# A two-layer transformer block on one core: the row-tiled TensorE blocks of a step are put together, with other PSUM banks and other orders on all engines

## The chip, the core and the metric

The kernel runs on one core of a Trainium2 chip. The core has five engines that work at the same time: TensorE (PE in the profile; PEld are its weight loads), VectorE (DVE), ScalarE (ACT), GpSimd (POOL) and SyncE (SP), each with a list of instructions of its own, and they wait for each other by semaphores. The metric is the time of one execution on the device in microseconds (us); lower is better.

## The reference, cut to what matters

The input x is 16 sequences of 128 tokens with 128 features. First comes a gated cross-attention to a context of 120 rows, then two layers of the following on the result:

```python
for l in range(2):
    h = shift_token(x)                       # half of the features come from the token before
    q, k, v = split(h @ wqkv[l], 3)          # 8 heads of 64
    q, k = rotary_xpos(l2norm(q) * qs, l2norm(k) * ks)
    o = softmax(mask(8 * q @ k.T)) @ v       # window: the last 64 tokens
    x = x + o @ wo[l]
    h = layernorm(shift_token(x)) * lg + lb
    a, g = split(h @ w1[l] + b1[l], 2)       # 341 hidden features
    x = x + (a * gelu(g)) @ w2[l] + b2[l]
return x_in + tanh(gate) * x
```

All arithmetic is in float32.

## The kernel before, in words

An item is one sequence in one layer: 32 items, 16 of each layer. Every engine walks through steps n (`pipeline`), and in step n it works on several items at once, each at another stage: `at(d)` is item n + d, so `at(5)` is an item that begins and `at(0)` one that ends. The order of the calls in an engine's `step` is the order of its instructions; nothing is reordered by a planner at run time. What ties the engines together are the waits inside the called functions.

The stages of an item m, with the engine of each:

- `project_q`, `project_k`, `project_v` (TensorE): one product of 512 columns each, into one PSUM bank.
- `squares` (ScalarE) squares q (s = 0) and k (s = 1); `turns` (VectorE) multiplies q or k by the cosine and sine tables, two instructions each; `squared` (VectorE) sums the squares by head; `clamped` (GpSimd) bounds them; `lengths` (ScalarE) makes the inverse lengths by Ln and Exp.
- `rotate` (GpSimd) adds the two halves of the rotation, for q and for k; `unit_k` (GpSimd) multiplies k by its inverse lengths.
- `rows_T` (TensorE) transposes q and k in 16 pieces, each from 64 of the 128 rows (`row_tiles`); `rows_out` (ScalarE) copies them to SBUF.
- `scores_` (TensorE) is 8 products that contract over 64 rows; `maxima_` (VectorE) scales, masks and finds the row maxima, for the even heads (a = 0) and the odd ones (a = 1); `weights` (ScalarE) is four exponentials for each half; `inverse` (VectorE) and `normalise` (GpSimd) divide by the sums, again by halves.
- `weights_T` (TensorE) transposes the weights in the same 16 pieces; `weights_out` (ScalarE) copies them out.
- `v_rows` (ScalarE) copies v out; `attend` (TensorE) multiplies weights and v, 64 columns wide; `heads_out` (ScalarE) copies the result; `out_proj` (TensorE) and `attn_residual` (VectorE) finish the item.

A group of four items of a layer then has its feed-forward part. It is spread over the steps of the next period of four: `deviation`, `dev_square`, `dev_out` and `variance` (the layernorm), `dev_rstd` and `normed_h`, then in one step three chunks of `hidden` (two products each), with `chunk` (gelu on ScalarE, which needs another function table: one table load to gelu and one back), `gate` (VectorE) and three products `back`, and `update`. The last two groups are in `tail_step`. The cross-attention of a group of four sequences runs in the steps before n = 6 (`tokens_T`, `context_T`, `queries`, `values`, `x_scores`, `probs_T`, `mixed`, `out_T` and what belongs to them).

TensorE's order in a step before (lines 741 to 793): attend, project_q, a hidden chunk, the last back product of the group ahead, deviation, out_proj, weights_T, hidden chunks, project_k, back, project_v, variance, back, scores_, rows_T. PSUM has eight banks, named QB, KB, FB, TQ, TK, SA, SB, OB (line 174). rows_T and project_v write TQ (rows_T TK too); scores_ and weights_T write SA and SB; hidden chunks borrow TQ/TK and QB/KB.

Weights and inputs come by DMA at the start, from SP's and ScalarE's queues; SP stores the output of a group of four sequences when it is ready (line 280). No DMA stands in the steps between.

Of the kernel before, what the change touches and what calls it, by code (L numbers as in the profile page):

```python
# [69 lines left out]
def build(nc, x, ctx_768, pack, small, tabs, wqkv, wo, w1, w2, out):  # L70
    ctx = ExitStack()
    with ctx:
# [102 lines left out]
        HA, HG = (TQ, QB, TQ), (TK, KB, TK)  # L175
        TA, TG, TF = (TQ, QB, SA), (TK, KB, SB), (OB, FB)
# [110 lines left out]
        def _(pool):  # L287
# [81 lines left out]
            def step(n, at, on):  # L369
                if on(2):  # L370
                    unit_k(at(2))
                if n == -11:
                    context_in(0)
                    context_in(1)
                    normed(1)
                if n == -9:
                    bias_gated()
                if (g := x_at(n, 8)) is not None:
                    add_bias(g)
                if n == -8:  # L380
# [5 lines left out]
                if (G := group_at(n, 7)) is not None:  # L386
                    normed_h(G)
                if on(3):
                    clamped(at(3))
                if on(0):  # L390
                    normalise(at(0), 1)
                    normalise(at(0), 0)
                if on(3):
                    rotate(at(3), 0)
                    rotate(at(3), 1)

            pipeline(step, -11, ITEMS + 4)


        @block.tensor  # L400
        def _(pe):
# [24 lines left out]
            def project_q(m, n):  # L426
# [4 lines left out]
                if m.i > 0:  # L431
                    pe.wait_ge(tq_done, m.i)
                if (G := group_at(n, 7)) is not None:
                    pe.wait_ge(u_ready[1], G + 1)
                qkv(m, 0, QB)

            def project_k(m, n):
                if m.i > 0:
                    pe.wait_ge(tk_done, m.i)
                if (G := group_at(n, 6)) is not None:  # L440
                    pe.wait_ge(gl_ready[1], G + 1)
                qkv(m, 1, KB)

            def project_v(m, n):
                pe.wait_ge(rT_ready, min(m.i + 2, ITEMS))
                if m.i > 0:
                    pe.wait_ge(v_ready, m.i)
                if (G := group_at(n, 6)) is not None:
                    pe.wait_ge(u_ready[2], G + 1)
# [117 lines left out]
            def hidden(G, c, n):  # L567
# [4 lines left out]
                if c == 0:  # L572
                    pe.wait_ge(hn_ready, G + 1)
                    pe.wait_ge(layer_w1, layer + 1)
                    pe.wait_ge(rT_ready, min(n + 4, ITEMS))
                    pe.wait_ge(v_ready, min(n + 2, ITEMS))
                elif c == 1:
                    pe.wait_ge(tq_done, min(n + 6, ITEMS))
                    pe.wait_ge(tk_done, min(n + 5, ITEMS))
                if c < 2 and G > 0:  # L580
                    pe.wait_ge(u_ready[2 if c == 0 else 1], G)
                    pe.wait_ge(gl_ready[2 if c == 0 else 1], G)
                elif c == 2:
                    pe.wait_ge(u_ready[0], G + 1)
                    pe.wait_ge(gl_ready[0], G + 1)
# [3 lines left out]
            def tail_value(G, c):  # L589
# [7 lines left out]
                elif c == 0:  # L597
                    pe.wait_ge(rT_ready, ITEMS)
                    pe.wait_ge(v_ready, ITEMS)
                    pe.wait_ge(u_ready[2], G)  # L600
                elif c == 1:
                    pe.wait_ge(u_ready[1], G)
# [45 lines left out]
            def rows_T(m, n):  # L648

                if m.i > 0:  # L650
                    pe.wait_ge(rT_ready, m.i)
                if m.i > 1:
                    pe.wait_ge(v_ready, m.i - 1)
                if (G := group_at(n, 6)) is not None:
                    pe.wait_ge(u_ready[2], G + 1)
                    pe.wait_ge(gl_ready[2], G + 1)
                pe.wait_ge(aq_done, m.i + 1)
                pe.wait_ge(mk_done, m.i + 1)
                row_tiles(lambda c: cs[m.j][:, c * 128:(c + 1) * 128], TQ, rT_ps)

            def scores_(m):

                pe.wait_ge(rT_ready, m.i + 1)
                if m.i >= 2:
                    pe.wait_ge(pt_ready, m.i - 1)
                elif m.i > 0:
                    pe.wait_ge(nm_done[0], m.i)
                    pe.wait_ge(nm_done[1], m.i)
                for c in range(PAIRS):
# [5 lines left out]
            def weights_T(m):  # L675

                if m.i + 1 < ITEMS:
                    pe.wait_ge(nm_done[0], m.i + 2)
                    pe.wait_ge(nm_done[1], m.i + 2)
                else:  # L680
                    pe.wait_ge(pt_ready, m.i)
                pe.wait_ge(pn_ready[0], m.i + 1)
                pe.wait_ge(pn_ready[1], m.i + 1)
                row_tiles(lambda c: pp[m.j][:, c // PAIRS, c % PAIRS, :], SA, pt_ps)
# [56 lines left out]
            def step(n, at, on):  # L741
                if (g := x_at(n, 8)) is not None:
                    mixed(g)
                if on(0):
# [17 lines left out]
                if on(1):  # L762
                    weights_T(at(1))
                if (G := in_step(n, 6)) is not None:
                    hidden(G, 1, n)
# [4 lines left out]
                if (G := in_step(n, 6)) is not None:  # L770
                    hidden(G, 2, n)
# [4 lines left out]
                if (G := in_step(n, 6)) is not None:  # L776
                    back(G, 0)
                if on(2):
                    project_v(at(2), n)
# [8 lines left out]
                if (G := in_step(n, 6)) is not None:  # L788
                    back(G, 1)
# [549 lines left out]
```

## Time and profile before

| | |
|---|---|
| median of three runs | 381.65 us (381.0 to 381.99) |
| span of the profiled execution | 380.0 us; the runs are 1.0 to 2.0 us longer than this span, the median 1.65 |
| TensorE busy | 357.8 us, 94% |
| ScalarE busy | 317.9 us, 84% |
| VectorE busy | 285.1 us, 75% |
| GpSimd busy | 220.2 us, 58% |
| four steps of the period, 200.24 to 239.16 | 38.92 us |

The profile is of one execution. A time line lists instructions in order of time, neighbours of one kind merged: its columns are the start in us, the time covered, the engine, the line of the kernel, the operation, what it writes and reads with the shapes, the count, and in square brackets the idle time of the engine ahead and what ended it. A matmul row overlaps the next one, since products are pipelined. In a group's row the number behind the bar is the busy time, then the mean of one in ns. TensorE's products in float32 are two instructions each here.

### The profile page before, as it was taken

How to read it: one execution, taken by the hardware profiler on the slowest of the kernel's cores; microseconds unless marked ns; L12 is line 12 of the kernel's file. 1: busy time of each engine (PE TensorE's matmuls, PEld its weight loads, DVE VectorE, ACT ScalarE, POOL GpSimd, SP SyncE). 2: the span in 40 equal slices, each digit the busy share in tenths (PEclk: the TensorE clock that was granted, in tenths of full speed). 3: DMA queues.
4: the chain of work that ended last, by engine and by line, in shares of the span. 5: the costliest groups of instructions: out<-in, count | busy, mean ns of one | idle time of the engine just before them, and what ended most of it. 6: DMA issues, size and time to landing. Idle time of an engine off the chain costs nothing.

```text
span 380.0 us, 8962 instructions
## 1 busy us (share of the span) xinstructions
PE 357.8 (94%) x3014; PEld 233.0 (61%) x3014; DVE 285.1 (75%) x1098; ACT 317.9 (84%) x914; POOL 220.2 (58%) x232
## 2 busy tenths in 40 slices
PE   6987699998999999999999999999999999998896
PEld 5875375676765466656665565657665666475554
DVE  3666897997999579777987697869785978574343
ACT  3356488999989899989999899989998999799561
POOL 1576748667758466755776477737682778164110
PEclk9699898999999999999999999999999999999999
DMA  7900000000000000000000000000000000000001
GB/s 238 346 16 1 2 1 1 2 3 3 2 2 2 2 0 2 3 0 2 2 3 1 2 3 1 2 1 3 2 2 0 3 2 0 29 3 0 29 0 57
DMA packets 2546, 7.30 MB, mean 19 GB/s; under 512 B 413, under 2 KB 653, under 8 KB 2501
## 3 DMA queue, kind: packets, MB, share of 16 engines
q1 hardware_dynamic: 1701, 4.41, 3.4%
q10 hardware_dynamic: 720, 1.99, 1.6%
q8 instruction: 25, 0.41, 0.5%
q0 software_dynamic: 80, 0.33, 0.3%
q14 instruction: 20, 0.16, 0.1%
HBM read 5.68 MB, written 1.05 MB: 18 GB/s over the span
## 4 chain that ended last, share of the span: by engine, by line
PE 63%; ACT 21%; DVE 3%; POOL 2%; issue 2%; DVEq 0%; ACTq 0%; POOLq 0%
PE ps L423 18%; ACT pp L928 7%; PE ps L645 7%; PE ps L704 7%; PE ps L672 6%; PE ps L697 5%; PE ps L586 5%; PE ps L621 4%; PE ps L587 4%; ACT rT L942 2%; ACT vv L947 2%; PE ps L714 2%; ACT oT L938 2%; ACT sqr L847 2%; ACT pT L933 2%
## 5 line engine op out<-in xcount | busy, mean ns | idle before, releaser
L423 PE MATMUL ps<-wqkv_raw,xs 128*128 128x512 f32 x192 | 101.7, 632 | 4.0 <-DVE sn L1156 4.0
L928 ACT ACTIVATE pp<-pp,nm 128x128 f32<-128x128 f32 x256 | 99.1, 394 | 0.0
L348 POOL TENSOR_TENSOR cs<-cs,sn 128x512 f32<-128x512 f32 x64 | 81.5, 1274 | 8.2 <-DVE sn L1156 7.6
L341 POOL TENSOR_TENSOR pp<-pp,pri 128x512 f32<-128x512 f32 x64 | 66.5, 1039 | 20.6 <-DVE pri L1179 19.9
L1172 DVE CUSTOM_DVE_ANT_0 pp<-ps,tb,rr 128x128 f32<-128x128 f32 x256 | 74.4, 348 | 0.6
L1153 DVE TENSOR_TENSOR cs<-ps,ctab 128x512 f32<-128x512 f32 x64 | 44.0, 688 | 13.8 <-ACT sqr L847 13.5
L360 POOL TENSOR_SCALAR ssc<-ss 128x16 f32<-128x16 f32 x32 | 7.8, 244 | 79.9 <-DVE ss L1164 79.9
L928 ACT ACTIVATION_READ_ACCUMULATOR pp<-pp,nm 128x1 f32 x256 | 49.6, 194 | 0.0
L423 PEld LDWEIGHTS ps<-wqkv_raw,xs 128*128 128x128 f32 x192 | 31.4, 191 | 29.2 <-issue 23.1
L672 PEld LDWEIGHTS ps<-rT 64*128 64x128 f32 x512 | 31.8, 191 | 23.4 <-issue 23.4
L1164 DVE TENSOR_REDUCE ss<-sqr 128x16 f32<-128x1024 f32 x32 | 38.5, 1203 | 10.1 <-ACT sqr L847 9.9
L704 PEld LDWEIGHTS ps<-oT,wo_raw 128*128 128x128 f32 x256 | 32.7, 192 | 21.0 <-ACT oT L938 12.8
L1156 DVE TENSOR_TENSOR sn<-ps,stab 128x512 f32<-128x512 f32 x64 | 43.6, 681 | 0.0
L847 ACT ACTIVATE sqr<-ps 128x512 f32<-128x512 f32 x64 | 37.7, 589 | 4.4 <-PE ps L423 4.2
L704 PE MATMUL ps<-oT,wo_raw 128*128 128x128 f32 x256 | 34.8, 279 | 4.6 <-ACT oT L938 4.5
L672 PE MATMUL ps<-rT 64*128 64x128 f32 x512 | 37.9, 288 | 0.7 <-ACT pT L933 0.7
L355 POOL TENSOR_TENSOR cs<-cs,rr 128x512 f32<-128x512 f32 x32 | 33.3, 1042 | 7.8 <-ACT rr L856 6.4
L933 ACT ACTIVATE pT<-ps 128x1024 f32<-128x1024 f32 x32 | 32.4, 1014 | 4.2 <-PE ps L645 4.2
L697 PE MATMUL ps<-pT,vv 128*64 128x128 f32 x512 | 35.0, 279 | 0.0
L942 ACT ACTIVATE rT<-ps 128x1024 f32<-128x1024 f32 x32 | 32.4, 1014 | 2.8 <-PE ps L645 2.8
L1200 DVE SCALAR_TENSOR_TENSOR uu<-ps,b_all,gl 128x512 f32<-128x512 f32 (+1 forms) x24 | 17.9, 749 | 19.9 <-ACT gl L966 19.9
L697 PEld LDWEIGHTS ps<-pT,vv 128*64 128x64 f32 x512 | 27.3, 137 | 3.1 <-issue 0.9
(143 smaller groups left out, 587.7 us busy)
## 6 DMA issues: line engine op xcount, KB each, us to landing
wqkv_raw<-in_wqkv_dram SPq DMA_DIRECT2D x2, 768.0 KB, 15.5
out_dram<-shared SPq DMA_DIRECT2D x4, 256.0 KB, 2.3
w_raw<-in_w_dram ACTq DMA_DIRECT2D x1, 682.0 KB, 8.6
xt<-in_x_dram SPq DMA_DIRECT2D x2, 256.0 KB, 7.0
wo_raw<-in_wo_dram ACTq DMA_DIRECT2D x1, 512.0 KB, 10.9
xt<-in_x_dram SPq DMA_DIRECT2D x1, 512.0 KB, 12.1
w_raw<-in_w_dram ACTq DMA_DIRECT2D x1, 384.0 KB, 14.2
ct<-in_ctx_dram SPq DMA_DIRECT2D x2, 180.0 KB, 7.8
```

The source lines that it names most:

```text
L341: T(pp[m.j][:, a, :, :], pp[m.j][:, a, :, :], pri[m.j][:, a * 4:a * 4 + 4].unsqueeze(2).to_broadcast([128, PAIRS, 128]), ALU.mult).then_in ...
L348: T(cs[m.j][:, part], cs[m.j][:, part], sn[m.j][:, part], ALU.add).then_inc((aq_done, ak_done)[s], 1)
L423: mm(ps[:, bank, :], xs[:, m.b, 0:N], wqkv_raw[:, m.layer, part * INNER:(part + 1) * INNER], start=True, stop=True).then_inc((q_ps, k_ps, ...
L672: last = mm(ps[:, SA + a, c * 128:(c + 1) * 128], rT[m.j][r, c, :], rT[m.j][r, PAIRS + c, :], start=True, stop=True)
L697: last = mm(ps[a * 64:a * 64 + 64, OB, c * 128:(c + 1) * 128], vv[m.j][:, h * DH:(h + 1) * DH], pT[m.j][:, a * PAIRS + c, :], start=True, ...
L704: last = mm(ps[:, OB, Y], wo_raw[:, m.layer, c, :], oT[m.j][:, c, :], start=(c == 0), stop=(c == PAIRS - 1))
L847: A(sqr[m.j][:, s * INNER:(s + 1) * INNER], ps[:, s, :], ACT.Square).then_inc((sqq_done, sqk_done)[s], 1)
L928: A(pp[m.j][:, a, c, :], pp[m.j][:, a, c, :], ACT.Exp, bias=nm[m.j][:, a * 4 + c:a * 4 + c + 1], scale=-1.0, accum_out=psum_[m.j][:, a * 4 ...
L933: A(pT[m.j][:].rearrange("p c (a n) -> p a c n", n=64), ps[:, SA:SA + 2, :].rearrange("p a (c n) -> p a c n", n=64), ACT.Copy).then_inc(pt ...
L1153: V.tensor_tensor(heads(cs[m.j], s), ps[:, QB + s, :].rearrange("p (h d) -> p h d", d=DH), ctab[:, m.layer, s, :].unsqueeze(1).to_broadcas ...
L1156: V.tensor_tensor(sn[m.j][:, part].rearrange("p (h u e) -> p h u e", u=2, e=32), turned, stab[:, m.layer, s, :].rearrange("p (u e) -> p u ...
L1172: last = V.tensor_tensor_reduce(out=pp[m.j][:, a, c, :], in0=ps[:, SA + a, c * 128:(c + 1) * 128], in1=msk[:], scale=rr[m.j][:, h:h + 1], ...
```

## The change

TensorE's step begins with weights_T, scores_, rows_T and attend, in this order; then come project_v, project_q, the last back product, deviation, out_proj, project_k, variance, and at the end the three hidden chunks together and two back products. rows_T now writes QB and KB, the banks of q and k; weights_T writes TQ and TK; the hidden chunks borrow TQ/TK, SA/SB and QB/KB. The waits follow the banks: project_q and project_k wait for rows_out (`rT_ready`) of the item two ahead of theirs, project_v for weights_out (`pt_ready`), rows_T for both `turns` of the next item. scores_ and weights_T work on the item that is one further along than before (`at(2)` and `at(0)` in place of `at(3)` and `at(1)`), rows_T and project_v too.

The other engines get new orders. GpSimd: clamped, normalise of half 0, unit_k, normalise of half 1, the rotations. ScalarE: weights_out, the exponentials of half 1, dev_rstd, rows_out, heads_out, v_rows, squares of q, lengths, squares of k, dev_square, the three gelu chunks between the two table loads, the exponentials of half 0; in a step with hidden chunks the exponentials of half 1 stand at its end too, and not in the next step. VectorE: squared, inverse of half 0, maxima, inverse of half 1, turns of q, update, dev_out, turns of k, attn_residual, gates. The cross-attention's instructions move by a step or within the step. The arithmetic is the same.

```diff
-        HA, HG = (TQ, QB, TQ), (TK, KB, TK)
-        TA, TG, TF = (TQ, QB, SA), (TK, KB, SB), (OB, FB)
+        HA, HG = (TQ, SA, QB), (TK, SB, KB)
+        TA, TG, TF = (SA, QB, TQ), (SB, KB, TK), (OB, FB)
...
+                if on(4):
+                    clamped(at(4))
+                if on(1):
+                    normalise(at(1), 0)
+                if on(4):
+                    unit_k(at(4))
+                if on(1):
+                    normalise(at(1), 1)
+                if on(5):
+                    rotate(at(5), 0)
+                    rotate(at(5), 1)
...
+                if m.i > 1:
+                    pe.wait_ge(rT_ready, m.i - 1)
+                elif m.i > 0:
+                    pe.wait_ge(tq_done, m.i)
+                qkv(m, 0, QB)
...
+            def project_v(m, n):
                 if m.i > 0:
+                    pe.wait_ge(pt_ready, m.i)
                 qkv(m, 2, TQ)
...
+                row_tiles(lambda c: cs[m.j][:, c * 128:(c + 1) * 128], QB, rT_ps)
...
+                row_tiles(lambda c: pp[m.j][:, c // PAIRS, c % PAIRS, :], TQ, pt_ps)
...
             def step(n, at, on):
+                if on(0):
+                    weights_T(at(0), n)
+                if on(2):
+                    scores_(at(2), n)
+                if on(3):
+                    rows_T(at(3), n)
+                if on(0):
+                    attend(at(0))
                 if (g := x_at(n, 8)) is not None:
                     mixed(g)
-                if on(0):
-                    attend(at(0))
                 if (g := x_at(n, 13)) is not None:
                     tokens_T(g)
+                if on(1):
+                    project_v(at(1), n)
                 if on(5):
                     project_q(at(5), n)
-                if (G := in_step(n, 6)) is not None:
-                    hidden(G, 0, n)
...
                 if on(0):
                     out_proj(at(0))
-                if on(1):
-                    weights_T(at(1))
...
                 if on(5):
                     project_k(at(5), n)
...
                 if (G := in_step(n, 6)) is not None:
+                    hidden(G, 0, n)
+                    hidden(G, 1, n)
+                    hidden(G, 2, n)
+                    back(G, 0)
                     back(G, 1)
-                if on(3):
-                    scores_(at(3))
-                if on(4):
-                    rows_T(at(4), n)
...
             def step(n, at, on):
                 if on(0):
                     weights_out(at(0))
...
+                if on(1) and in_step(n, 7) is None:
+                    weights(at(1), 1)
                 if (G := in_step(n, 5, GROUPS - 1)) is not None:
                     dev_rstd(G)
...
                 if on(3):
                     rows_out(at(3))
...
                 if on(0):
                     heads_out(at(0))
...
+                if on(1):
+                    v_rows(at(1))
                 if on(5):
                     squares(at(5), 0)
                 if on(4):
                     lengths(at(4))
...
+                if on(5):
+                    squares(at(5), 1)
+                if (G := in_step(n, 4, GROUPS - 1)) is not None:
+                    dev_square(G)
...
                     nc.scalar.preload_act_table_set("gelu_and_others")
                     chunk(G, 0)
...
+                    chunk(G, 1)
+                    chunk(G, 2)
+                    nc.scalar.preload_act_table_set("natural_log_exp_and_others")
+                if on(2):
+                    weights(at(2), 0)
+                if on(2) and G is not None:
+                    weights(at(2), 1)
```

## Rows read from the trace of the kernel before

**Rows 1.** The page: busy time of each engine, share, instructions.

```profile
PE 357.8 (94%) x3014; PEld 233.0 (61%) x3014; DVE 285.1 (75%) x1098; ACT 317.9 (84%) x914; POOL 220.2 (58%) x232
```

**Rows 2.** Busy time by stretch: from:to, length, busy us of each engine, clock.

```profile
69.04:104.18 35.14, 34.04 (x351) 24.14 (x351) 31.96 (x131) 34.38 (x113) 24.68 (x26) 1.00 0.01 2
200.24:214.65 14.41, 14.38 (x99) 7.71 (x95) 9.18 (x31) 12.73 (x33) 6.89 (x8) 1.00 0.00 1
200.24:239.16 38.92, 38.56 (x338) 23.69 (x334) 30.96 (x115) 36.21 (x105) 24.55 (x26) 1.00 0.01 1
356.29:380.00 23.71, 20.08 (x113) 13.03 (x112) 8.82 (x15) 10.48 (x13) 1.27 (x1) 1.00 0.06 23
```

**Rows 3.** Time line of TensorE's products, scores_ of one step to weights_T of the next.

```profile
213.06 1.16 PE L672 MATMUL ps<-rT 64*128 64x128 f32 x16
214.06 0.66 PE L645 MATMUL ps<-pk_,cs 64*128 64x64 f32 x16
214.65 1.09 PE L697 MATMUL ps<-pT,vv 128*64 128x128 f32 x16
215.67 1.13 PE L423 MATMUL ps<-wqkv_raw,xs 128*128 128x512 f32 x2
216.63 1.02 PE L621 MATMUL ps<-uu,w_raw 85*128 85x512 f32 x2
217.49 1.05 PE L704 MATMUL ps<-oT,wo_raw 128*128 128x128 f32 x8
218.48 0.71 PE L645 MATMUL ps<-pk_,pp 64*128 64x64 f32 x16
```

**Rows 4.** Time line, 218.25 to 218.56: out_proj's last products, weights_T's first loads.

```profile
218.05 0.50 PE L704 MATMUL ps<-oT,wo_raw 128*128 128x128 f32 x3
...
218.48 0.20 PEld L645 LDWEIGHTS ps<-pk_,pp 64*128 64x128 f32 x4
```

**Rows 5.** Time line of ScalarE, same step: rows_out, heads_out, exponentials, squares, lengths.

```profile
214.75 1.02 ACT L942 ACTIVATE rT<-ps 128x1024 f32<-128x1024 f32 x1 [0.32 <-PE ps L645]
215.79 0.60 ACT L938 ACTIVATE oT<-ps 128x512 f32<-128x512 f32 x1
216.28 0.39 ACT L928 ACTIVATE pp<-pp,nm 128x128 f32<-128x128 f32 x1
...
217.82 0.57 ACT L847 ACTIVATE sqr<-ps 128x512 f32<-128x512 f32 x1
218.30 0.20 ACT L851 ACTIVATE lns<-ssc 128x16 f32<-128x16 f32 x1
218.53 0.31 ACT L856 ACTIVATE rr<-lns,backt 128x16 f32<-128x16 f32 x1
```

**Rows 6.** Groups of instructions: busy us, mean ns, idle time ahead and its cause.

```profile
L341 POOL TENSOR_TENSOR pp<-pp,pri 128x512 f32<-128x512 f32 x64 | 66.5, 1039 | 20.6 <-DVE pri L1179 19.9
L355 POOL TENSOR_TENSOR cs<-cs,rr 128x512 f32<-128x512 f32 x32 | 33.3, 1042 | 7.8 <-ACT rr L856 6.4
...
L966 ACT ACTIVATE gl<-ps,b_all 128x512 f32<-128x512 f32 x16 | 11.0, 687 | 3.9 <-PE ps L611 3.4 <-PE ps L587 0.2
L984 ACT ACT_TABLE_LOAD x6 | 7.7, 1283 | 0.1
L951 ACT ACTIVATE dsq<-ps 128x512 f32<-128x512 f32 x8 | 4.7, 586 | 0.3 <-PE ps L721 0.3
...
L1191 DVE COPY hn<-ps 128x512 f32<-128x512 f32 x8 | 5.5, 690 | 4.7 <-ACT dsq L951 4.7
```

**Rows 7.** Time line of ScalarE: the first instruction of dev_rstd, and rows_out behind it.

```profile
231.15 0.67 ACT L955 ACTIVATE lnl<-ps,epst 128x512 f32<-128x512 f32 x1
...
232.38 1.00 ACT L942 ACTIVATE rT<-ps 128x1024 f32<-128x1024 f32 x1
```

**Rows 8.** Busy time by stretch, as rows 2: a gap on TensorE, and after it.

```profile
38.00:41.69 3.69, 0.18 (x3) 0.00 (x1) 2.38 (x7) 1.56 (x4) 2.67 (x4) 1.00 0.00 0
44.00:46.00 2.00, 2.00 (x18) 1.44 (x18) 2.00 (x4) 1.67 (x4) 0.87 (x3) 0.50 0.00 0
```

More of the change, by code:

```diff
@@ L369, in step @@
             def step(n, at, on):
-                if on(2):
-                    unit_k(at(2))
-                if n == -11:
+                if n == -13:
                     context_in(0)
@@ L385, in step @@
                     scaled_w1()
-                if (G := group_at(n, 7)) is not None:
+                if (G := group_at(n, 5)) is not None:
                     normed_h(G)
-                if on(3):
-                    clamped(at(3))
-                if on(0):
[L391 to L397, printed above, removed]
+                if on(4):
[9 more added lines that the diff above has]
+                    rotate(at(5), 1)
+            pipeline(step, -13, ITEMS + 2)
         @block.tensor
@@ L1008, in step @@
                     heads_out(at(0))
-                if on(2):
-                    weights(at(2), 1)
-                if (G := in_step(n, 4, GROUPS - 1)) is not None:
-                    dev_square(G)
                 if (g := x_at(n, 11)) is not None:
                     values_out(g)
+                if on(1):
+                    v_rows(at(1))
                 if on(5):
@@ L1234, in step @@
             def step(n, at, on):
+                if (G := in_step(n, 10)) is not None and G >= NG:
+                    result(G - NG)
+                if (g := x_at(n, 7)) is not None:
+                    stack_in(g)
+                if on(4):
+                    squared(at(4))
+                if on(1):
+                    inverse(at(1), 0)
+                if (g := x_at(n, 9)) is not None:
+                    sums(g)
+                if on(2):
+                    maxima_(at(2), 0)
+                    maxima_(at(2), 1)
+                if (g := x_at(n, 8)) is not None:
+                    residual(g)
+                if on(1):
+                    inverse(at(1), 1)
+                if (g := x_at(n, 10)) is not None:
+                    maxima(g)
                 if on(5):
                     turns(at(5), 0)
+                if (G := in_step(n, 7)) is not None:
+                    update(G)
                 if (g := x_at(n, 8)) is not None:
                     stats_out(g)
-                if (G := in_step(n, 10)) is not None and G >= NG:
-                    result(G - NG)
                 if n == -14:
@@ L1245, in step @@
                     stats_x(g)
+                if (G := in_step(n, 4, GROUPS - 1)) is not None:
+                    dev_out(G)
+                if on(5):
+                    turns(at(5), 1)
                 if on(0):
                     attn_residual(at(0))
-                if on(2):
-                    inverse(at(2), 1)
                 if (G := in_step(n, 6)) is not None:
```

159 lines of the change are left out of this document (51 added, 108 removed).

## The prediction, made before the result was known

> **What bounds the kernel now.** I read the page's busy shares first, then the busy times by stretch, then TensorE's and ScalarE's instructions in order of time over two steps, then the groups for the durations. The shares show TensorE at 94% and ScalarE at 84% of the span [rows 1]. The stretches show where that holds: from 200.24 to 239.16, which is exactly four steps (one period of the feed-forward work), TensorE is busy 38.56 of 38.92 us and ScalarE 36.21 [rows 2]. So before the change TensorE sets the pace and ScalarE follows 7% behind it. GpSimd has 24.55 and VectorE 30.96 of the 38.92; neither sets anything by its sum.
>
> A letter stands for a block below: W weights_T, S scores_, R rows_T, A attend, Q, K, V the projections, O out_proj. n is the step, and its place in the period is n mod 4: 0 has deviation and variance, 1 dev_rstd, 2 the hidden products, 3 the last back product.
>
> **What the change takes off TensorE.** W, S and R work on 64 rows (64\*128 in their rows), A on 64 columns (128\*64), everything else on the whole array [rows 3]. Where the shape changes, weights are not loaded ahead: O's products stand 0.11 apart, so the last starts at 218.27, yet the first load of W starts at 218.48, 0.20 later and not 0.11 [rows 4]. That is 0.09 of emptying; the load before the first product is then bare as well: 0.10 for a full one (Q, after a change, takes 215.67 to 216.63 = 0.96, the back product behind it 0.86 [rows 3]), 0.05 for a half one. One change costs 0.14 (into W or A) to 0.20 (into Q, V, K or S). Before, a step has five: into A, Q, W, K and S, 0.14 + 0.20 + 0.14 + 0.20 + 0.20 = 0.88. After, W, S, R stand together and three are left: into W, A and V, 0.14 + 0.14 + 0.20 = 0.48. Gain 0.40 a step, 32 steps: 12.8 us, if nothing else is late. The Trainium skill (TensorEngine Tiling (Array Packing), Key Properties) says that changing the tiling mode drains TensorE, and rows 4 agree with 0.09 and a bare load. By that rule alone the time would be 382 - 13 = 369 us; it is the first rival below.
>
> **What the change puts in the way.** The new orders close loops between engines that take each engine's instructions in order. I follow one step of after, with W's first instruction at 0, hand-over between engines 0.05 (A ends at 214.65 + 1.09 = 215.74 [rows 3], its reader starts at 215.79 [rows 5]).
>
> The chain of a plain step: W takes 0.71 [rows 3], so weights_out starts at 0.76. The next ScalarE instruction starts 0.91 later (1.02 less the 0.11 by which ScalarE overlaps: 215.79 + 0.60 against 216.28 [rows 5]): 1.67. Now come four exponentials, weights(n+1, 1), 216.28 to 217.82 = 1.54 [rows 5]: 3.21. Then rows_out, full 1.02: 4.23. Q(n+5) now waits for it, as R has taken Q's bank: it starts at 4.28 and ends 1.13 later [rows 3]: 5.41. squares 5.46, 0.48 to lengths, 0.23 to its second half, 0.31 for that [rows 5]: 6.48. POOL's unit_k(n+4) waits for it: 6.53, 1.04 [rows 6]: 7.57. Behind unit_k in POOL's order stands normalise(n+1, 1), 1.04 [rows 6]: 8.61. And W(n+1) waits for that: 8.66. TensorE's own work in the step is 6.7: S 1.00, R 0.59, A 1.02, Q 0.96, O 0.99, W 0.64 [rows 3], K and V as Q, 7.12, less 0.40. ScalarE's is 7.3: two wide copies at 0.91, eight exponentials 3.08, two narrow copies at 0.49, two squares at 0.48, lengths 0.5. So 8.66 is a loop of the order alone, and both engines idle in it. From the start of squares to the next W it is 3.20 in every step. What waits behind: O and K behind Q; lengths and the squares of K behind squares; the second normalise and both rotations behind unit_k, which R wants only a step later.
>
> n mod 4 = 1: dev_rstd stands between the exponentials and rows_out, 231.15 to 232.38 = 1.23 [rows 7]. Step 8.66 + 1.23 = 9.89.
>
> n mod 4 = 2: Q at 4.28, 0.10 bare load, then Q, O 0.88, K, six hidden and two back products at 0.86 each: 4.38 + 0.86 + 0.88 + 0.86 + 5.16 + 1.72 = 13.86, emptying 0.09: the next W at 13.95. That is 0.46 less than now (14.41 [rows 2]). But ScalarE is late: the last hidden product ends at 12.30, gelu chunk 2 from 12.35 (0.69 [rows 6], 0.59 to the next), the table load 1.28 [rows 6] to 14.22, then all eight exponentials, 3.08: free at 17.30, 3.35 after the next W.
>
> n mod 4 = 3: weights_out therefore starts at 3.35 and not at 0.76, and W, S, R are long done. A waits for it: 4.42; A 1.02, V 0.96 [rows 3]: Q at 6.40, done 1.02 later, squares 7.47, next W at 10.67. K comes after Q, back and O (2.60): 9.00, done 10.02; squares of K and four exponentials keep ScalarE until 12.09, 1.42 after that W.
>
> n mod 4 = 0: weights_out 1.42, four exponentials, rows_out done at 4.89, Q from 4.94, then deviation, O, K: K starts at 4.94 + 0.10 + 0.86 + 0.86 + 0.88 = 7.64 and is done at 8.66. Only then squares of K (0.48) and dev_square 0.59 [rows 6], hand-over, dev_out 0.69 [rows 6], and variance, which stands ahead of the next W: 8.71 + 0.48 + 0.59 + 0.05 + 0.69 + 0.05 = 10.57; variance 0.10 + 0.86 and 0.09 of emptying: W at 11.62. Before, K and V of TensorE lay between deviation and variance and hid this; now about 2 us of TensorE is empty.
>
> Period: 11.62 + 9.89 + 13.95 + 10.67 = 46.13 against 38.92 [rows 2], +7.2. The loops eat the 1.6 us of saved changes and four times as much beside.
>
> The whole, from W(0): A(0) starts at 69.04 now [rows 2]; the chains ahead of it are those of the cross-attention, no shorter and no longer by the orders, so I leave it (W(0) at 67, 2 us ahead of A; +-5). Steps 0 to 3: four plain steps are 34.6; the cross-attention's instructions stand behind lengths and in one step (values_out) ahead of v_rows, so they make the next weights_out late: +7 (0 to +10), 41.6, against 35.14 now [rows 2]. Steps 4 to 6: 11.6 + 9.9 + 14.0 and 1.2 for what is left of the cross-attention: 36.7. Step 7: 10.7. Steps 8 to 26: five of each, four of mod 3: 5 x (11.62 + 9.89 + 13.95) + 4 x 10.67 = 220.0. Step 27 has no Q and K, so lengths comes right behind v_rows (7.1), next W at 9.8. 28: the variance chain from deviation, 7.6. 29: normed_h ahead of two normalise, 7.9. From W(30) to A(31): 9.1. From A(31) to the end 23.7 as now [rows 2]. Sum 67 + 41.6 + 36.7 + 10.7 + 220.0 + 9.8 + 7.6 + 7.9 + 9.1 + 23.7 = 434.1 of span. The span now is 380.0 and the median of the runs 381.65, so 1.65 lies around it: 435.8, said as 435.
>
> No DMA is moved, and the table loads stay two per group. VectorE's new order I cost at nothing: its last instruction of the loop (inverse) is ready when the exponentials are, 2 us before normalise can start; without that cover it would add at most what it is late. **Bounds of what the trace does not show:** whether unit_k really comes last in POOL's loop. If normalise found POOL free each time, three of four steps lose one 1.04: about 20 us less in all. Upward: gaps on TensorE; in this trace its clock fell to 0.5 (1.2 GHz) at 44 to 46, after it had been busy 0.18 of 3.69 us [rows 8]. The gaps I expect are 1.5 to 2.5 us, shorter than that one, so I take no loss; if it fell once a period, Q or K and A would take twice their 0.9: about 2 us, 13 in all.
>
> **Rivals.**
> 1. The other side, faster: 369 us. One mechanism: the loop through Q, squares, lengths, unit_k and normalise closes within TensorE's own 6.7 us of a step, so only the saved changes show. For it: rows 4. Against it: the sum of the loop's own rows is 8.66, it would have to be 2 us shorter, and each link is a wait or an order in the code. Chance 0.05.
> 2. Only the waits in the feed-forward steps bind (variance behind dev_out; A behind gelu and eight exponentials), unit_k's place doesn't: then TensorE's own list ends two of the steps, mod 1 at 5.51 + 0.10 + 0.86 + 0.88 + 0.86 + 0.09 = 8.30 and mod 3 at 9.00 + 0.86 + 0.09 = 9.95. Period 11.62 + 8.30 + 13.95 + 9.95 = 43.8, +4.9; six and a half periods and 2 us at the ends: 381.65 + 34 = 416. For it: POOL is busy only 24.55 of 38.92 [rows 2]; against it: the order in POOL's list. Chance 0.12.
> 3. As the forecast, and the clock falls in the gaps: 435 + 13 = 448. For it rows 8, against it the length of the gaps. Chance 0.10.
> 4. No change that a measurement can tell (within 0.3%, 1.1 us; the runs shown lie 1.0 us apart): gain and loops would have to cancel. Chance 0.02.
>
> **How the numbers follow.** Forecast 435 with chance 0.66; what is left, 0.05, is a time between 382 and 410. Range: down to 410, below rival 2, since the bound of unit_k's place alone is 20; up to 452, above rival 3. It leaves out rivals 1 and 4 and the middle: 0.12, and some for steps mis-sized beyond it. Faster 0.05, the same 0.02, slower 0.93.
>
> **What would show it.** Right: TensorE's share falls to some 82%; POOL's normalise of the second half starts where unit_k ends; W's loads are ended by POOL; variance's load by VectorE's dev_out; A by ScalarE's weights_out after the eight exponentials; period near 46, with the hidden step alone shorter. The changes: three bare loads a step. Wrong: TensorE still at 94% or more, W's waits not ended by POOL, or a period under 40.

## The result, and the profile after

The changed kernel takes 454.54 us (median of four runs, 451.83 to 457.35); the kernel before, on the same chip, 381.32 (379.83 to 381.99). The ratio is 1.193, with a 95% interval of 1.187 to 1.199: 73 us slower. The profiled execution has a span of 452.0 us against 380.0. Forecast were 435 us and a range of 410 to 452: the direction and the stalls came as forecast, the clock did not, and the time is 2.5 us above the range.

The shares of the page, to be read against [rows 1]:

```profile
PE 365.3 (81%) x3014; PEld 237.3 (53%) x3014; DVE 285.0 (63%) x1098; ACT 322.1 (71%) x914; POOL 218.3 (48%) x232
```

No engine has more instructions than before, and every busy sum is within 8 us of its old one, yet 72 us were added. So the engines stand idle more, TensorE 87 us in place of 22. The waits of after say for whom (engine, line waited for, what ended the wait: us in total, times, longest):

```profile
POOL cs L355 <- ACT rr L844: 102.9, 32, 7.1
...
ACT sqr L835 <- PE ps L424: 37.3, 55, 1.9
```

and the same view for TensorE's products alone:

```profile
PE ps L640 <- POOL pp L341: 22.4, 17, 2.2
PE ps L687 <- ACT pT L921: 21.4, 17, 2.5
PE ps L720 <- DVE hn L1180: 11.9, 7, 1.9
PE ps L424 <- ACT rT L930: 11.1, 17, 1.3
```

The line numbers have moved: L424 is a projection, L640 the 16 pieces of weights_T or rows_T, L687 attend, L720 variance, L355 unit_k, L341 normalise, L835 squares, L844 the end of lengths, L921 weights_out, L930 rows_out, L1180 dev_out. The four rows of TensorE are 66.8 of its 86.7 us of idle time: W behind normalise, attend behind weights_out, variance behind dev_out, Q behind rows_out. With the two rows above them they close the ring of the prediction: unit_k waits for lengths, squares for Q, Q for rows_out, W for normalise.

One period by steps, each from W(n)'s first load to W(n+1)'s (from:to, length, busy us of PE, PEld, DVE, ACT and POOL, clock; the two numbers behind it are of the DMA). The first four are n mod 4 = 0, 1, 2 and 3; the fifth is another step with n mod 4 = 3, n = 15:

```profile
162.37:173.87 11.50, 9.10 (x82) 5.47 (x83) 8.55 (x31) 9.33 (x33) 6.90 (x7) 1.00 0.01 1
173.87:183.88 10.01, 7.12 (x79) 4.74 (x78) 6.48 (x28) 8.23 (x24) 5.89 (x7) 1.00 0.00 1
183.88:197.85 13.97, 13.90 (x94) 7.66 (x94) 9.94 (x34) 10.82 (x25) 8.07 (x8) 1.00 0.01 2
...
245.75:256.75 11.00, 7.77 (x81) 5.22 (x80) 6.16 (x25) 8.29 (x26) 3.43 (x5) 1.00 0.01 1
292.24:304.89 12.65, 9.42 (x81) 5.88 (x80) 6.17 (x25) 8.30 (x26) 3.43 (x5) 0.87 0.00 1
```

Only in the third is TensorE full, 13.90 of 13.97, and only there does the grouping show its gain: 0.44 less than before's 14.41 [rows 2]. In the others it idles 2.4 to 3.2 us.

Where the 72 us of span lie, counted from W to W in both traces: 5.4 ahead of the first W (68.51 against 63.14; W(0) stands one step earlier in the kernel before), 8.2 in steps 0 to 3 (43.6 against 35.4), 8.2 in steps 4 to 7, 43.8 in steps 8 to 27, 7.1 in steps 28 to 30, and 0.6 less behind. From W(8) to W(24) there are four whole periods: 190.7 against 155.7, a period of 47.7 in place of 38.9.

**Three stalls in the rows.** In a step with n mod 4 = 1, unit_k and the normalise it keeps back (time lines: start, time covered, engine, line, and in brackets the idle time ahead and what ended it):

```profile
276.12 1.04 POOL L355 TENSOR_TENSOR cs<-cs,rr 128x512 f32<-128x512 f32 x1 [0.69 <-ACT rr L844]
277.12 1.04 POOL L341 TENSOR_TENSOR pp<-pp,pri 128x512 f32<-128x512 f32 x1
```

And, on TensorE, the W that waits for the end of that normalise, 278.16:

```profile
278.30 0.71 PE L640 MATMUL ps<-pk_,pp 64*128 64x64 f32 x16 [1.66 <-POOL pp L341]
```

In a step with n mod 4 = 0, ScalarE's squares of k and dev_square behind them, then dev_out, then variance, with W only behind that:

```profile
265.34 0.60 ACT L835 ACTIVATE sqr<-ps 128x512 f32<-128x512 f32 x1 [1.57 <-PE ps L424]
265.83 0.59 ACT L939 ACTIVATE dsq<-ps 128x512 f32<-128x512 f32 x1
```
```profile
266.46 0.69 DVE L1180 COPY hn<-ps 128x512 f32<-128x512 f32 x1 [1.81 <-ACT dsq L939]
```
```profile
267.21 1.13 PE L720 MATMUL ps<-dsq,ones 128*128 128x512 f32 x2 [1.90 <-DVE hn L1180]
268.26 0.53 PE L640 MATMUL ps<-pk_,pp 64*128 64x64 f32 x10
```

From the hidden step into the next one, the table load and eight exponentials ahead of weights_out:

```profile
291.34 1.28 ACT L1008 ACT_TABLE_LOAD   x1
292.63 0.40 ACT L916 ACTIVATE pp<-pp,nm 128x128 f32<-128x128 f32 x1
...
295.72 1.00 ACT L921 ACTIVATE pT<-ps 128x1024 f32<-128x1024 f32 x1
```

and attend behind it, with the projections that follow:

```profile
296.87 1.32 PE L687 MATMUL ps<-pT,vv 128*64 128x128 f32 x16 [2.47 <-ACT pT L921]
298.11 3.40 PE L424 MATMUL ps<-wqkv_raw,xs 128*128 128x512 f32 x4
```

The last row holds what the forecast did not: V and Q cover 3.40 us, where the same four instructions in step 15 cover 1.98, behind an attend that waited just as long:

```profile
250.37 1.09 PE L687 MATMUL ps<-pT,vv 128*64 128x128 f32 x16 [2.47 <-ACT pT L921]
251.40 1.98 PE L424 MATMUL ps<-wqkv_raw,xs 128*128 128x512 f32 x4
```

The granted clock of those stretches:

```profile
297.50:301.00 3.50, 3.50 (x13) 1.62 (x10) 0.00 (x0) 1.32 (x3) 0.00 (x0) 0.51 0.00 0
251.00:254.50 3.50, 3.50 (x19) 1.89 (x16) 0.45 (x1) 2.34 (x6) 0.00 (x0) 1.00 0.02 5
```

In the first the engine is busy throughout at 1.2 GHz, in the second at 2.4. Five of the six steps with n mod 4 = 3 have such a stretch, each behind a gap of 2.46 or 2.47 us; in all the trace has 45.2 of its 452.0 us at the lower level (mean granted clock 0.950), that of before 13.7 of 380.0 (0.982). Two of these stretches lie in steps 2 and 4, behind gaps of 2.19 and 1.90 us.

### The profile page after: what moved, and what is told of

Its sections match the earlier page's. It is cut to its first block, busy times and chain, and to the rows that moved or that the text cites. A ratio compares the mean times of both kernels' runs of the same rounds, so it can differ in the third digit from the quotient of the medians.

```text
span 452.0 us, 8890 instructions
## 1 busy us (share of the span) xinstructions
PE 365.3 (81%) x3014; PEld 237.3 (53%) x3014; DVE 285.0 (63%) x1098; ACT 322.1 (71%) x914; POOL 218.3 (48%) x232
## 4 chain that ended last, share of the span: by engine, by line
PE 44%; ACT 29%; POOL 4%; issue 4%; DVE 2%; POOLq 0%
PE ps L424 14%; ACT pp L916 13%; PE ps L687 5%; PE ps L694 4%; ACT pT L921 4%; PE ps L640 4%; PE ps L583 3%; PE ps L582 3%; ACT rT L930 3%; POOL pp L341 2%; POOL cs L355 2%; PE ps L720 2%; ACT sqr L835 2%; ACT L1008 2%; PE ps L664 2%
## 5 line engine op out<-in xcount | busy, mean ns | idle before, releaser
L424 PE MATMUL ps<-wqkv_raw,xs 128*128 128x512 f32 x192 | 107.6, 651 | 11.3 <-ACT rT L930 11.1
L348 POOL TENSOR_TENSOR cs<-cs,sn 128x512 f32<-128x512 f32 x64 | 80.7, 1273 | 13.5 <-DVE sn L1145 13.4
L355 POOL TENSOR_TENSOR cs<-cs,rr 128x512 f32<-128x512 f32 x32 | 33.3, 1042 | 102.9 <-ACT rr L844 102.9
L1161 DVE CUSTOM_DVE_ANT_0 pp<-ps,tb,rr 128x128 f32<-128x128 f32 x256 | 72.3, 347 | 0.6
L341 POOL TENSOR_TENSOR pp<-pp,pri 128x512 f32<-128x512 f32 x64 | 66.4, 1039 | 12.3 <-DVE pri L1168 12.2
L835 ACT ACTIVATE sqr<-ps 128x512 f32<-128x512 f32 x64 | 38.2, 596 | 37.4 <-PE ps L424 37.3
L687 PE MATMUL ps<-pT,vv 128*64 128x128 f32 x512 | 40.2, 305 | 21.4 <-ACT pT L921 21.4
L424 PEld LDWEIGHTS ps<-wqkv_raw,xs 128*128 128x128 f32 x192 | 31.5, 201 | 40.3 <-ACT rT L930 26.2
L687 PEld LDWEIGHTS ps<-pT,vv 128*64 128x64 f32 x512 | 32.0, 152 | 24.4 <-issue 23.3
L921 ACT ACTIVATE pT<-ps 128x1024 f32<-128x1024 f32 x32 | 32.5, 1015 | 16.1 <-PE ps L640 16.0
L1145 DVE TENSOR_TENSOR sn<-ps,stab 128x512 f32<-128x512 f32 x64 | 43.6, 681 | 0.0
L640 PEld LDWEIGHTS ps<-pk_,pp 64*128 64x128 f32 x512 | 19.5, 142 | 44.9 <-issue 44.9
L694 PEld LDWEIGHTS ps<-oT,wo_raw 128*128 128x128 f32 x256 | 33.8, 193 | 16.3 <-issue 10.4
L640 PE MATMUL ps<-pk_,pp 64*128 64x64 f32 x512 | 23.5, 232 | 22.5 <-POOL pp L341 22.4
L1153 DVE TENSOR_REDUCE ss<-sqr 128x16 f32<-128x1024 f32 x32 | 38.9, 1214 | 0.6
L664 PE MATMUL ps<-rT 64*128 64x128 f32 x512 | 39.2, 295 | 0.0
L664 PEld LDWEIGHTS ps<-rT 64*128 64x128 f32 x512 | 34.6, 203 | 1.2 <-issue 1.2
L930 ACT ACTIVATE rT<-ps 128x1024 f32<-128x1024 f32 x32 | 32.2, 1006 | 1.8 <-PE ps L640 1.7
```

The source lines that it names most:

```text
L341: T(pp[m.j][:, a, :, :], pp[m.j][:, a, :, :], pri[m.j][:, a * 4:a * 4 + 4].unsqueeze(2).to_broadcast([128, PAIRS, 128]), ALU.mult).then_in ...
L348: T(cs[m.j][:, part], cs[m.j][:, part], sn[m.j][:, part], ALU.add).then_inc((aq_done, ak_done)[s], 1)
L424: mm(ps[:, bank, :], xs[:, m.b, 0:N], wqkv_raw[:, m.layer, part * INNER:(part + 1) * INNER], start=True, stop=True).then_inc((q_ps, k_ps, ...
L640: last = tr(ps[:, bank + u, c * 64:c * 64 + 64], t(c)[r, :], idn[r, r])
L664: last = mm(ps[:, SA + a, c * 128:(c + 1) * 128], rT[m.j][r, c, :], rT[m.j][r, PAIRS + c, :], start=True, stop=True)
L687: last = mm(ps[a * 64:a * 64 + 64, OB, c * 128:(c + 1) * 128], vv[m.j][:, h * DH:(h + 1) * DH], pT[m.j][:, a * PAIRS + c, :], start=True, ...
```

## The experiments

Theory A: GpSimd's loop alone (unit_k ahead of the second normalise) makes the loss. Theory B: several loops through the in-order lists, GpSimd's and ScalarE's nearly equal in length, so that one of them opened leaves the next. Theory C: the grouping with its banks costs by itself, whatever the orders (Q waits for rows_out, since R writes Q's bank; R waits for both turns of the next item). Beside them stands the clock. The first seven runs are built from the kernel after, the last two from the kernel before; the ratios are against the kernel before, which took 380.4 to 381.6 us beside them. The four runs of the kernel after lie 5.5 us apart, with a granted clock of 0.953 in the shortest and 0.940 in the longest, and each of the first five edits has two runs: a difference of a few us in the medians is not sharp.

**unit_k behind the second normalise**

```diff
                     normalise(at(1), 0)
-                if on(4):
-                    unit_k(at(4))
                 if on(1):
                     normalise(at(1), 1)
+                if on(4):
+                    unit_k(at(4))
```

> The changed kernel with GpSimd's unit_k behind both halves of normalise, and nothing else. Theory A (the step is a loop through GpSimd alone, as the prediction's bound has it): steps mod 1 and mod 3 lose up to 1.04 us each and the plain steps too, 20 us in all, about 434. Theory B (behind GpSimd's loop stands one of ScalarE that is nearly as long: K, squares of k, four exponentials, weights_out; 10.44 - 0.76 = 9.68 a step mod 1 against 9.89): mod 1 gets shorter and mod 2 longer by as much, -0.2 us a period, 450 to 454. Theory C (the banks: Q behind rows_out, whatever the other engines do): no change.

Measured: 448.41 us, ratio 1.179 (1.170 to 1.189), 6 us less than after, with intervals that overlap. The three steps of a period that this order touches (n mod 4 = 0, 1, 2):

```profile
303.84:316.18 12.34, 9.32 (x83) 5.51 (x83) 9.36 (x32) 10.06 (x34) 6.78 (x7) 1.00 0.01 2
316.18:324.49 8.31, 7.04 (x79) 4.73 (x78) 5.25 (x26) 6.65 (x17) 4.90 (x6) 1.00 0.01 2
324.49:339.81 15.32, 14.20 (x96) 7.72 (x95) 11.18 (x36) 12.29 (x30) 9.18 (x9) 1.00 0.00 0
```

The second is 1.70 shorter, and the other two are 0.84 and 1.35 longer. The W that is no longer held by GpSimd comes at 324.49 and is done at 325.20, while ScalarE has the squares of k and four exponentials still ahead of weights_out:

```profile
324.60 0.60 ACT L835 ACTIVATE sqr<-ps 128x512 f32<-128x512 f32 x1 [0.71 <-PE ps L424]
325.10 0.39 ACT L916 ACTIVATE pp<-pp,nm 128x128 f32<-128x128 f32 x1
...
326.63 1.01 ACT L921 ACTIVATE pT<-ps 128x1024 f32<-128x1024 f32 x1
```

So what GpSimd gives back, ScalarE's list takes. The steps with n mod 4 = 3 are shorter too (11.6 to 11.8 for some 12.5), and the next one gives that back. A period with the lower clock behind its hidden step takes 47.75 in place of 48.14, and from W(8) to W(24) it is 190.9 for 190.7. The spans of the two traces differ by 3.9 us, and that lies ahead and behind: 1.6 less in steps 0 to 7, 2.5 less in steps 24 to 30. Theory A is out, and the bound "about 20 us less" of the prediction too; theory B's 450 to 454 is missed by 1.6 us.

**dev_square ahead of the squares of k**

```diff
-                if on(5):
-                    squares(at(5), 1)
                 if (G := in_step(n, 4, GROUPS - 1)) is not None:
                     dev_square(G)
+                if on(5):
+                    squares(at(5), 1)
```

> The changed kernel with ScalarE's dev_square ahead of the squares of k. Theory of the prediction (variance waits for squares of k, dev_square and dev_out in a row): the step mod 0 falls from 11.5 to about 9.5, as W is then held by normalise; the squares of k come 0.4 later into the step mod 1, so -1.7 us in each of seven periods, -12 in all, about 442. If the step is held by the banks alone (theory C): no change.

Measured: 439.66 us, ratio 1.156 (1.144 to 1.169), 15 us less. The step with variance:

```profile
298.88:308.48 9.60, 9.10 (x82) 5.48 (x83) 7.74 (x30) 8.23 (x28) 6.09 (x7) 1.00 0.01 3
```

9.60 in place of 11.50: the stall of variance came from a single pair in ScalarE's list.

**Half of the exponentials ahead of gelu**

```diff
                 G = in_step(n, 6)
+                if on(2) and G is not None:
+                    weights(at(2), 0)
...
                     nc.scalar.preload_act_table_set("natural_log_exp_and_others")
-                if on(2):
+                if on(2) and G is None:
                     weights(at(2), 0)
```

> The changed kernel; in the six steps with hidden chunks the first four exponentials stand ahead of the table load to gelu, the other four stay behind the load back. Theory (A of the step behind waits for weights_out, which waits for eight exponentials; the gap of 2.47 us on TensorE then lets its clock fall in five of six such steps): the gap shrinks by 1.54 to about 0.9, the clock stays at 2.4 GHz, and the step mod 3 falls from 12.5 to 9.4, -3.0 us six times, -18, about 436. If the clock falls for another reason than this gap, only -1.54 six times: about 445. If the hidden products wait for gelu (chunk 0 comes 1.5 later): no gain.

Measured: 438.26 us, ratio 1.153 (1.143 to 1.162), 16 us less. The step behind the hidden one:

```profile
288.66:298.01 9.35, 7.78 (x81) 5.23 (x80) 6.02 (x25) 6.64 (x18) 3.40 (x5) 1.00 0.00 1
```

9.35 against 11.00 at the same clock and 12.65 at the lower one: four exponentials and the clock, both off the path.

**The gap ahead of attend filled with products**

```diff
+                if in_step(m.i, 7) is not None:
+                    for _ in range(10):
+                        mm(ps[:, OB, 0:128], ones[:], ones[:], start=True, stop=True)
                 pe.wait_ge(v_ready, m.i + 1)
```

> The changed kernel with ten products of ones on ones (results not used) ahead of attend in each step behind a hidden one, 2.2 us of TensorE work in the gap of 2.47. Theory (the gap lets the clock fall, and that costs 1.4 to 1.65 a time: steps of 12.40 to 12.65 against the one of 11.01 in which it did not fall): every step mod 3 takes about 11.0, five times -1.5, about 446. If the clock's fall costs nothing there (ScalarE holds the step anyway): no change; if the products come in attend's way, slower.

Measured: 445.02 us, ratio 1.170 (1.165 to 1.176), 9.5 us less, with ten products more in each of these steps. The added row, and the step:

```profile
291.91 2.50 PE L684 MATMUL ps<-ones 128*128 128x128 f32 x20
294.45 1.09 PE L690 MATMUL ps<-pT,vv 128*64 128x128 f32 x16
```
```profile
289.82:300.83 11.01, 10.21 (x101) 7.54 (x100) 6.17 (x25) 8.31 (x26) 3.44 (x5) 1.00 0.01 2
```

Attend comes no earlier in the step (4.63 behind W, as in after), yet five of the six steps take 11.01, the last, without Q and K, 10.16 for 11.78, and the clock stays at 2.4 GHz in all of them. So the 1.4 to 1.65 us above 11.01 are the clock's, and the empty 2.47 us are what lets it fall, since with work in them it does not. Behind step 0, three stretches at 1.2 GHz are left before the end, behind the 1.90 us ahead of variance in three of six such steps, where they cost 0.03 to 0.66 us each. W(30) to W(31), which has no added product, takes 7.50 for 10.38: there the clock stayed up too, and why is not shown (the runs of the three edits above have 3.4 us at 1.2 GHz in it and take 9.13 to 9.15; after has 6.8). Of the 9.5 us, 7.8 are the filled steps. The rest is a balance of what the edit does not touch: 2.9 less in W(30) to W(31), 1.9 less in steps 0 to 6, W(0) 1.8 later, and 1.2 more in steps 8 to 26.

**All three orders together**

The edit is that of the first three runs together.

> The changed kernel with the three order edits of the runs before together: unit_k last, dev_square ahead of the squares of k, four exponentials ahead of gelu. Theory B (loops of the engines' orders, worked out as in the prediction with ScalarE's second loop in it): steps mod 0 to 3 of 10.2, 8.8, 15.3 and 8.4, period 42.7 against 47.9, so -34 us, about 420. If the three gains simply added (6 + 15 + 16 us by the runs): 417. Theory C (the banks hold the step): no less than the best of the three, 438.

Measured: 420.48 us (420.38 to 420.58), ratio 1.102 (1.098 to 1.107), 34 us less, as worked out. One whole period, and TensorE's longest wait in it:

```profile
275.49:318.44 42.95, 38.45 (x335) 23.14 (x334) 31.04 (x115) 36.36 (x105) 24.46 (x25) 1.00 0.00 1
```
```profile
300.20 1.12 PE L424 MATMUL ps<-wqkv_raw,xs 128*128 128x512 f32 x2 [1.44 <-ACT rT L930]
```

Each single edit gave 6, 15 and 16 us, in sum 37. In the period TensorE waits 1.8 us with Q for rows_out, 1.6 with attend for weights_out and 1.1 with R. The longest is the bank's: Q waits for rows_out, as R has taken Q's bank. That is theory C's kind of wait. 4.0 us per period are still missing.

**ScalarE's, GpSimd's and VectorE's lists rewritten**

Here rows_out comes behind two exponentials in place of four, lengths and dev_square ahead of the squares of q, the other four exponentials ahead of the squares of k, six of eight ahead of gelu; unit_k and normed_h last on GpSimd; dev_out early on VectorE. The core of the edit:

```diff
+                if on(1):
+                    if not early:
+                        weights(at(1), 1, (0, 1))
                 if on(3):
                     rows_out(at(3))
...
+                if on(4):
+                    lengths(at(4))
...
                 if on(5):
                     squares(at(5), 0)
...
+                if on(2):
+                    weights(at(2), 0)
...
                     squares(at(5), 1)
```

> The changed kernel's TensorE order and banks untouched; ScalarE's, GpSimd's and VectorE's lists rewritten so that no instruction stands behind one that is ready later: half of the exponentials behind rows_out, lengths and dev_square ahead of the squares of q, four exponentials ahead of the squares of k, dev_rstd late, six of eight exponentials ahead of gelu, unit_k and normed_h last, dev_out ahead of turns. Theory B (only the orders cost; the grouping itself gains 0.4 us a step on TensorE): steps of 8.4, 8.4, 13.4 and 7.4, period about 38 against 38.92 of the kernel before; with a longer start and end some 375 to 388. Theory C (the grouping and its banks cost by themselves, since weights_T and attend stand in one step with only two blocks between them): well above the kernel before, 400 or more.

Measured: 426.54 us, ratio 1.116 (1.112 to 1.121): a miss by some 40 us, and 6 slower than the three small edits. Three of the four steps became short (9.56, 7.47 and 7.87), the hidden one 17.7 to 19.6: 17.73 at 2.4 GHz throughout, 18.6 with 3.4 us at 1.2 GHz in it, 19.59 with 6.8. So its waits make it some 4 us longer than the 13.4 worked out, and the clock does the rest. TensorE there, and a wait of ScalarE's:

```profile
271.15 0.71 PE L640 MATMUL ps<-pk_,cs 64*128 64x64 f32 x16 [3.06 <-issue]
```
```profile
ACT rr L844 <- DVE nm L1166: 18.3, 21, 1.9
```

R waits 3.06 us. It writes the banks of q and k and so needs the turns of k of the next item, and these stand behind the squares of k, which this order had put behind four exponentials. And lengths, ahead of the squares, now waits for VectorE's maxima (L1166 belongs to them). The new bank wait of the change, R behind turns, is cheap only while the squares of k come early.

**The same lists with those two put right**

Compared with the run before: lengths behind the squares of q again, the squares of k between two halves of the exponentials, dev_square behind the squares of q, dev_rstd at the end of the step.

```diff
+                if on(4):
+                    lengths(at(4))
...
-                    weights(at(2), 0)
+                    weights(at(2), 0, (0, 1))
...
                     squares(at(5), 1)
+                if on(2):
+                    weights(at(2), 0, (2, 3))
```

> As the rewritten orders before it, with the two waits mended that its trace showed: lengths, which waits for the maxima of the item two ahead, stands behind the squares of q again; and the squares of k stand between the two halves of the exponentials, since rows_T now writes the bank of k and so waits for turns of the next item's k, which waits for these squares (in the rewritten kernel rows_T waited up to 3.2 us for it). Theory B (orders only): steps mod 0 to 3 of 8.3, 8.5, 14 and 7.5, period 38.3; with 2 to 4 us more at the start and at the end than the kernel before, 380 to 390. Theory C (the new banks tie rows_T to turns and project_q to rows_out, so that some order always waits): period over 40 and 395 or more, with rows_T or project_q as the place.

Measured: 401.27 us (398.08 to 403.11), ratio 1.051 (1.044 to 1.057). One period:

```profile
263.08:302.38 39.30, 37.31 (x335) 23.41 (x335) 31.03 (x115) 36.44 (x105) 24.50 (x25) 1.00 0.00 1
```

39.30 against 38.92 before [rows 2]: orders alone bring the period from 47.7 back to within 0.4 of the old one, but not below it. That is between the 38.3 of theory B and the "over 40" of theory C, and the time is in theory C's range: the steps with n mod 4 = 0 to 3 took 9.32, 6.78, 15.50 and 7.69 in place of 8.3, 8.5, 14 and 7.5. TensorE is busy 1.25 us less than before in the period, which is most of the saved changes; it gives them to waits (R 0.61 and 0.47 for turns, A 0.92 for weights_out). The rest of the 20 us of span lies outside the whole periods: from W to W 6.2 ahead of the first, 1.9 in steps 0 to 3, 4.2 in steps 4 to 7, 6.6 in steps 28 to 30, against 1.6 in steps 8 to 27. Part of it may be the clock: the trace has 31.6 us at the lower level against 13.7 before, 6.8 of them between W(30) and W(31), which takes 10.25. The rest is left open.

**Two more changes of mode in the kernel before, and the same product without a change**

The first puts one 128-column product of ones over the whole array between scores_ and rows_T, where it makes two more changes of shape; the second the same product ahead of project_v, where the array is whole anyway.

```diff
                 pe.wait_ge(mk_done, m.i + 1)
+                mm(ps[:, TQ, 0:128], ones[:], ones[:], start=True, stop=True)
                 row_tiles(lambda c: cs[m.j][:, c * 128:(c + 1) * 128], TQ, rT_ps)
```
```diff
+                mm(ps[:, TQ, 0:128], ones[:], ones[:], start=True, stop=True)
                 qkv(m, 2, TQ)
```

> The kernel before with one full-array product of ones on ones (two instructions of 128 columns, result overwritten) between scores_ and rows_T of each item, where none changes the array's shape. It prices the premise of the prediction: the product itself is 0.22 us, the two changes of shape that it makes 0.20 + 0.14. If a change of shape is paid in full in a kernel that TensorE bounds: 32 x 0.56 = 18 us more, about 399; if TensorE's emptying is hidden, as the run beside it: 388.

> The kernel before with the same extra product ahead of project_v, whose neighbours have its shape, so it changes no shape. 32 x 0.22 = 7 us more, about 388, if TensorE bounds each step; 11 less than the run with two changes more. No difference between the two would say that a change of shape costs nothing and that the grouping could gain nothing.

Measured: 392.01 us, ratio 1.027 (1.024 to 1.031), and 387.89, ratio 1.016 (1.012 to 1.020). Two changes a step cost 4.1 us in 32 steps (1.1% with some 0.5% either way), not 11. The traces say where the rest is. From W to W the kernel before takes 7.97, 8.57, 8.83 and 13.55; with the product alone 8.20, 8.79, 9.05 and 13.78, so 0.22 to 0.23 in every step; with the two changes 8.54, 8.57, 9.40 and 13.86. In the first and third of these the changes cost 0.34 and 0.35 more, which is 0.17 each and between the forecast's 0.14 and 0.20; in the fourth 0.08, as three of its hidden products, which start 0.06 to 0.11 us late without the changes, no longer do so with them; in the second even the product is hidden. The two products stand in different places, and there it matters: in that step out_proj waits 0.33 us for ScalarE, whose list goes from v_rows through exponentials, dev_rstd and rows_out to heads_out. The product ahead of project_v delays v_rows and is paid; the one ahead of rows_T stands behind project_v and is not. Where another engine already ends the step, a change of mode behind what that engine waits for costs nothing. That taking one away there gives nothing follows from it, but was not run.

## Why the prediction was wrong, step by step

**The loops: right in mechanism and in size.** The plain step's ring (Q, squares, lengths, unit_k, normalise, W) and the two stalls around the feed-forward work stand in the rows with the releasers named beforehand. The steps with n mod 4 = 0, 1 and 2 were worked out as 11.62, 9.89 and 13.95; they took 11.50, 10.01 and 13.97. The plain step itself, 8.66, stands nowhere alone, as steps 0 to 3 hold the cross-attention too. TensorE's share is 81%, some 82% was said.

**The clock: the step that failed.** "The gaps I expect are 1.5 to 2.5 us, shorter than that one, so I take no loss." The gap came as expected, 2.47 us, and the clock fell behind it in five steps of six. One longer gap with the lower clock behind it [rows 8] sets no floor for shorter ones, and the trace of before has a shorter one, which the prediction overlooked: 2.03 us at its start, with 1.2 GHz behind it:

```profile
9.38 0.79 PE L415 MATMUL ps<-pk_,bvm 128*128 128x128 f32 x2 [2.03 <-DVE bvm L1075]
```
```profile
9.38:12.80 3.42, 3.42 (x16) 3.42 (x17) 3.12 (x10) 0.53 (x3) 3.25 (x7) 0.50 1.03 352
```

No row of that trace showed 2.4 GHz kept behind a gap of 2 us (the longest behind which it stayed up is 1.55), so the cost should have stood in the sum between both its ends. Of the 17.9 us between the span forecast (434.1) and the one measured, 7.8 are these five steps above what they take with the gap filled, and 2.9 is W(30) to W(31) above what it takes in that run: 10.7. Steps 0 to 6, the same in both kernels, take 1.9 more than in that run, all of it in steps 2, 4 and 5 and with two more stretches at 1.2 GHz: 12.6 with them. The third rival had this mechanism and 13 us for it, with a chance of 0.10.

**Terms that were too small.** W(0) at 68.5 for 67, within the 5 given. Steps 0 to 3: 43.6 for 41.6, of which 1.1 are the clock's as above. Steps 4 to 6: 37.8 for 36.7, of which 0.8 are. The step with n mod 4 = 3 without the clock: 11.01 for 10.67, six times, 2.0. Together 4.7 beside the clock, all on the same side; with the clock 17.3 of the 17.9. The first three hold the cross-attention, which was estimated and not followed instruction by instruction; in the fourth weights_out starts 3.48 behind W for 3.35, and attend 4.63 for 4.42.

**The lower bound: wrong.** unit_k's place was to be worth "about 20 us"; alone it took 6 off the median and 0.4 off a period. The forecast followed the longest loop through each step and took its length as what would be won by opening it. ScalarE's ring (K, squares of k, four exponentials, weights_out) was within half a microsecond of it: the 1.70 that one step wins, the next pays back by 1.35. The second rival, 416 us, rests on the same mistake: in the run that does what it assumes, n mod 4 = 1 takes 8.31, just its 8.30, but the hidden step 15.32 for its 13.95, and n mod 4 = 3 11.6 to 11.8 for its 9.95.

**The saved changes of mode: right by the piece, too large in the sum.** The hidden step's 13.97, where TensorE bounds, has the 0.44 that was expected as 0.46. "12.8 us, if nothing else is late" counts all 32 steps; what the two runs on the kernel before show is that about half of the steps there can pay or gain. The Trainium skill (TensorEngine Tiling (Array Packing), Key Properties) states that a change of tiling mode drains TensorE; the runs agree, with 0.17 us a change. The first rival, built on that alone, fell because ScalarE and GpSimd, not TensorE, end most of the new steps.

**How much is order, how much the grouping.** Three moves of single steps in the lists, without touching a bank or TensorE's list, take back 34 of 73 us, and new lists 53. That is theory B's part. What remains, 20 us, is not shown to be order, banks or clock: the waits of R for turns and of Q for rows_out are the grouping's own and were seen in several variants, but a list that hides them may exist, and the first and last steps were not tried apart.

## What to carry to other kernels

Before blocks of one engine are regrouped, follow each value that is now made and used within the same step through all engines' in-order lists, and write down the second-longest ring beside the longest, since it caps what any single reordering gives back. Count a saving on an engine only in those steps that this engine ends: 0.17 us per change of mode was real in two steps of four and worth nothing in one. And a new gap of some 2 to 2.5 us on TensorE is to be priced twice, as the gap and as the slower products that can follow it (1.4 to 1.65 us behind 2.47 here).

## What the hardware showed that was not expected

The clock fell to 1.2 GHz behind empty stretches of 2.47 us on TensorE that lay between two busy ones, but not always: of six steps alike to 0.01 us in their gap, n = 15 kept 2.4 GHz, and what sets it apart is not shown. Behind the 1.90 us ahead of variance it fell in one step of six, and in three of six in the run with the gap filled. With ten products of no use in the gap it stayed up in all six. Doing useless work on TensorE while it waits took 7.8 us off these steps; it is still better not to wait, as four exponentials moved ahead of gelu gained 16.
